# A decoder layer's attention stage: quantised rows and scale diagonals on GpSimd, a PSUM copy on VectorE, skip sums later

## The edit

For batches 2 to 7 the scaling and rounding of the rows and the two diagonals move from VectorE to GpSimd, behind the store of the normalised rows of an earlier batch; the rounding takes three passes there instead of VectorE's three instructions. Batch 1 keeps its rows on VectorE. The copy of the transposed rows moves from ScalarE to VectorE, ahead of the maxima of step 2. The sum over the skip products moves from before the scaling of the first q and k products to behind the statistics of the residual.

```diff
@@ -343,6 +343,7 @@
         stored = [sem("stored%d" % a) for a in range(4)]
         early_ready, early_added = sem("early_ready"), sem("early_added")
         parts_copied = sem("parts_copied")
+        prow_step = sem("prow_step")
         front_step, dve_waited, pool_waited = sem("front_step"), sem("dve_waited"), sem("pool_waited")
 
         W13_EARLY = 4
@@ -576,16 +577,47 @@
                 pool.wait_ge(xn_ready, j + 1)
                 pool.dma_start(x1[:, ds(j * TB, TB), :], xn[:, :, :]).then_inc(x1_stored, 16)
 
-            root1(0)
-            x1_store(0)
-            pool.wait_ge(ctx_in, 16)
-            pool.wait_ge(skip_in, 16)
-            pool.wait_ge(k_stored, 32)
-            with pool.Fori(2, B) as b:
+            def front_rows(i):
+
+                pool.wait_ge(fstep, i * 5)
+                pool.sem_inc(pool_waited, 1)
+                pool.wait_ge(rs_ready, i)
+                pool.sem_inc(pool_waited, 1)
+                for t in range(TB):
+                    last = nc.gpsimd.tensor_scalar(diag[:, t, :], ident[:, :], xinv[:, t:t + 1], SCALE ** 0.5,
+                                                   ALU.mult, ALU.mult)
+                last.then_inc(diag_ready, 1)
+                pool.wait_ge(xqT_ready, i)
+                pool.sem_inc(pool_waited, 1)
+                nc.gpsimd.tensor_tensor(xqf[:, :, :], x1[:, ds(i * TB, TB), :], xs.unsqueeze(2).to_broadcast([P, TB, D]),
+                                        ALU.mult).then_inc(prow_step, 1)
+                pool.wait_ge(prow_step, (i - 2) * 2 + 1)
+                pool.sem_inc(pool_waited, 1)
+                nc.gpsimd.tensor_scalar(xqf[:, :, :], xqf[:, :, :], MAGIC, 1.0, ALU.add,
+                                        ALU.mult).then_inc(prow_step, 1)
+                pool.wait_ge(prow_step, (i - 2) * 2 + 2)
+                pool.sem_inc(pool_waited, 1)
+                nc.gpsimd.tensor_scalar(xq[:, :, :], xqf[:, :, :], MAGIC, 127.0, ALU.subtract,
+                                        ALU.min).then_inc(xq_ready, 1)
+
+            def batch(b):
                 skip_products(b - 2, work_banks(b - 1, False, False))
                 skip_spread(b - 2)
                 root1(b - 1)
                 x1_store(b - 1)
+
+            front_rows(2)
+            root1(0)
+            x1_store(0)
+            front_rows(3)
+            pool.wait_ge(ctx_in, 16)
+            pool.wait_ge(skip_in, 16)
+            pool.wait_ge(k_stored, 32)
+            with pool.Fori(2, B - 2) as b:
+                batch(b)
+                front_rows(b + 2)
+            with pool.Fori(B - 2, B) as b:
+                batch(b)
             pool.wait_ge(oq_ready, B)
             skip_products(B - 2, epilogue, "x1T_before")
 
@@ -854,7 +886,6 @@
                     if q + 1 < STEPS or not final:
                         exps(b, q + 1)
                     if q == 0 and not final:
-                        rows_copy(b + 1, w)
                         act.wait_ge(w_free[w.side("qk", 3)], w.after("qk", 3))
                         scales_copy(b + 1, w)
                     if q == 1 and not first:
@@ -1045,7 +1076,7 @@
 
         @block.vector
         def _(dve):
-            fs = Steps(dve, fstep, 7)
+            fs = Steps(dve, fstep, 5)
 
             def quantise_scales(src, amax, sc, inv, wcol, st):
 
@@ -1085,6 +1116,11 @@
             def front_scales(i):
                 fs.begin(i - 1, 1)
                 fs.wait()
+                if not isinstance(i, int) or i > 2:
+
+                    dve.sem_inc(dve_waited, 1)
+                    dve.wait_ge(xq_ready, i)
+                    dve.sem_inc(dve_waited, 1)
                 fs.done(nc.vector.tensor_scalar(xamax, xamax, CLIP_EPS, None, ALU.max))
                 fs.wait()
                 fs.done(nc.vector.reciprocal(xs, xamax))
@@ -1092,10 +1128,17 @@
                 fs.wait()
                 fs.done(nc.vector.tensor_scalar(xs, xs, 127.0, None, ALU.mult))
 
-            def front_rows(i):
-
-                dve.wait_ge(xqT_ready, i)
-                quantise_rows(x1[:, ds(i * TB, TB), :], xs, xqf, xq, fs, xq_ready)
+            def second_rows():
+
+                dve.wait_ge(xqT_ready, 1)
+                dve.wait_ge(fstep, 5)
+                x0.begin(1)
+                for t in range(TB):
+                    x0.done(nc.vector.tensor_scalar(xqf[:, t, :], x1[:, TB + t, :], xs[:, t:t + 1], MAGIC, ALU.mult,
+                                                    ALU.add))
+                x0.wait()
+                nc.vector.tensor_scalar(xq[:, :, :], xqf[:, :, :], MAGIC, 127.0, ALU.subtract,
+                                        ALU.min).then_inc(xq_ready, 1)
 
             def front_diag(i):
 
@@ -1176,6 +1219,12 @@
                             maskb[:, 1 - t:2, :].rearrange("p x n -> p (x n)"), -1.0, NO_MINIMUM, ALU.add, ALU.min,
                             negmax[:, o:o + 1]).then_inc(negmax_ready, 1)
 
+            def rows_copy(i, w):
+                side = w.side("xqT", 0)
+                dve.wait_ge(xqT_ready, i + 1)
+                nc.vector.tensor_copy(xqT[:, :, :], bank_bf(WORK[side]).rearrange("p (c n) -> p c n",
+                                                                                  c=C)).then_inc(w_free[side], 1)
+
             os2 = Steps(dve, ostep, 7)
 
             def sums_recip(b):
@@ -1252,19 +1301,19 @@
                     dve.wait_ge(x_rest, 16)
                     front_maxima(1)
                     front_scales(1)
-                    front_rows(1)
+                    second_rows()
                     front_diag(1)
                     front_maxima(2)
                 front_qk(b, 3, w)
                 if not first:
                     attn_scale(b - 1, w)
                     attn_scales(b - 1, w)
+                if not final:
+                    rows_copy(b + 1, w)
 
                 maxima(b, 2)
                 if not first:
                     attn_rows()
-                if skips:
-                    skip_sum(b - 2)
                 if not final:
                     value_scales(w)
                     front_qk(b + 1, 0, w)
@@ -1276,6 +1325,8 @@
                     residual1(b - 1, 0, w)
                     residual1(b - 1, 1, w)
                     normalise1(b - 1, w)
+                if skips:
+                    skip_sum(b - 2)
                 if not final:
                     front_qk(b + 1, 1, w)
                 if first:
@@ -1292,11 +1343,8 @@
                     front_qk(b + 1, 2, w)
                 if not first:
                     normalise1_end(b - 1)
-                if not final and ahead > 0:
-                    front_rows(b + 2)
-                    front_diag(b + 2)
-                    if ahead > 1:
-                        front_maxima(b + 3)
+                if not final and ahead > 1:
+                    front_maxima(b + 3)
                 if first:
                     round_weights(3)
                     ws.end()
```

## What the kernel has to compute

```python
def _act_quant(x):
    s = 127.0 / jnp.clip(jnp.max(jnp.abs(x), axis=-1, keepdims=True), 1e-05)
    return jnp.clip(jnp.round(x * s), -128.0, 127.0) / s
def _bitlinear(x, w):      # wq: weights rounded to -1, 0, 1
    return jnp.einsum('bnc,oc->bno', xq, wq)
qkv = _bitlinear(x, w_qkv).reshape(B, N, 3, H, D)
q, k, v = (qkv[:, :, 0], qkv[:, :, 1], qkv[:, :, 2])
attn = jnp.einsum('bnhd,bmhd->bhnm', q, k) * SCALE
attn = jax.nn.softmax(jnp.where(causal, attn, NEG), axis=-1)
out = jnp.einsum('bhnm,bmhd->bnhd', attn, v).reshape(B, N, C)
x = _layernorm(x + _bitlinear(out, w_proj))
# then, in the convolution's stage, with kv the products of v and x2:
y = y + kv * skip
out = jnp.einsum('bhijl,bhil->bhjl', y, x1r)
```

## Baseline

| what | value |
|---|---|
| median of 3 runs | 716.03 us (715.24 to 718.29) |
| profiled execution, its span | 714.58 us, 712.8 us |
| busy over the span: TensorE, VectorE, ScalarE, GpSimd | 610.6, 558.6, 398.4, 373.8 us |
| idle of ScalarE before `probsT`, before `xqT`, 60 to 240 us | 8.3, 0.5 us |
| ScalarE's `rows_copy` (L800) | 1006 ns each |
| GpSimd idle before the skip spread (L569), 60 to 240 us | 32.7 us |
| starts of VectorE's maxima of steps 2, 3 and 4 in one batch | 156.22, 162.78, 168.85 us |
| starts of the maxima of step 1 in three batches | 149.94, 176.61, 203.19 us |

### Its profile

How to read it: one execution, slowest core, us unless ns; L and a number is a source line. 1 busy time by engine, 2 the same in 40 slices (tenths; PEclk the granted TensorE clock), 3 DMA queues, 4 the chain that set the end, 5 groups by cost and what they waited for, 6 DMA issues and landing times.

```text
span 712.8 us, 13693 instructions
## 1 busy us (share of the span) xinstructions
PE 610.6 (86%) x4226; PEld 431.2 (60%) x4226; DVE 558.6 (78%) x1341; ACT 398.4 (56%) x1068; POOL 373.8 (52%) x300
## 2 busy tenths in 40 slices
PE   0766989889889759889799999999688999999990
PEld 0445666666666537667577777777566764555430
DVE  3667898999997878999988787878877755666385
ACT  4798898999999922122112121222246872677443
POOL 1000032233232349889889999999514663455443
PEclk9898999999999969999899999999899999999996
DMA  8989989999997040184211232121209513454383
GB/s 341 387 272 300 291 225 161 171 177 153 181 178 135 7 163 13 61 169 141 66 66 66 68 131 66 66 83 60 83 6 200 149 69 116 146 163 141 128 290 122
DMA packets 68892, 103.60 MB, mean 145 GB/s; under 512 B 3888, under 2 KB 40752, under 8 KB 68336
## 3 DMA queue, kind: packets, MB, share of 16 engines
q1 hardware_dynamic: 58240, 83.77, 45.1%
q0 software_dynamic: 10608, 19.29, 11.3%
HBM read 91.99 MB, written 50.45 MB: 200 GB/s over the span
## 4 chain that ended last, share of the span: by engine, by line
PE 55%; DVE 23%; ACT 12%; issue 5%; DMA 2%; POOL 1%; SPq 0%; DVEq 0%; POOLq 0%; ACTq 0%
PE ps L1927 23%; PE ps L2151 5%; DVE probs L1174 4%; ACT probs L785 4%; PE ps L1929 3%; PE ps L1757 3%; PE ps L1766 3%; PE ps L2021 2%; PE ps L1723 2%; PE ps L2172 2%; DVE kvl L1379 2%; PE ps L1808 2%; PE ps L2195 1%; DVE prod L1387 1%; PE ps L2125 1%
## 5 line engine op out<-in xcount | busy, mean ns | idle before, releaser
L1927 PE MATMUL ps<-kvh,toep 128*128 128x512 f32 x576 | 154.9, 424 | 7.7 <-DVE prod L1387 6.2
L901 ACT ACTIVATE kvh<-kv 128x1024 fp32r<-128x1024 f32 x64 | 54.2, 847 | 173.6 <-POOL kv L606 172.3
L1927 PEld LDWEIGHTS ps<-kvh,toep 128*128 128x128 f32 x576 | 112.1, 195 | 47.1 <-issue 21.0
L606 POOL TENSOR_TENSOR kv<-x1T,ctxT 128x1024 f32 (+1 forms) x63 | 129.6, 2079 | 16.6 <-PE ps L1929 10.1
L785 ACT ACTIVATE probs<-probs,small 128x128 f32<-128x128 f32 (+1 forms) x256 | 112.4, 446 | 1.7 <-DVE small L1174 1.7
L1387 DVE TENSOR_TENSOR prod<-ps,ctxT 128x2048 f32<-128x2048 f32 x32 | 73.2, 2288 | 26.1 <-PE ps L1929 25.5
L1174 DVE CUSTOM_DVE_ANT_0 probs<-ps,maskb 128x128 f32<-128x128 f32 (+1 forms) x256 | 73.3, 352 | 13.3 <-PE ps L1757 12.7
L548 POOL TENSOR_TENSOR small<-small 128x2 f32<-128x2 f32 x7 | 5.0, 712 | 134.7 <-DVE small L1226 134.7
L1397 DVE TENSOR_REDUCE red<-prod 128x256 f32<-128x2048 f32 x32 | 73.2, 2286 | 2.3
L1927 PE MATMUL ps<-kvl,toep 128*128 128x512 f32 x288 | 71.0, 390 | 2.6 <-DVE kvl L1379 2.6
L1766 PE MATMUL ps<-ident,probs 128*128 128x128 f32 x384 | 56.3, 286 | 10.7 <-ACT probsT L794 7.8
(11 more groups left out here) (215 smaller groups left out, 1200.1 us busy)
## 6 DMA issues: line engine op xcount, KB each, us to landing
slot_dram<-kpad SPq DMA_DIRECT2D x1, 17476.0 KB, 143.8
toep_dram<-k_dram SPq DMA_DIRECT2D x1, 16384.0 KB, 67.8
toep<-toep_dram SPq DMA_DIRECT2D x16, 1024.0 KB, 5.3
w<-w_t POOLq DMA_DIRECT2D x3, 2048.0 KB, 16.1
slot_x<-slot_dram SPq DMA_DIRECT2D x39, 128.5 KB, 2.1
ctxT<-ctx_t SPq DMA_DIRECT2D x1, 4096.0 KB, 29.8
yg<-y_dram SPq DMA_DIRECT2D x16, 256.0 KB, 3.5
out<-orow SPq DMA_DIRECT2D x16, 256.0 KB, 2.1
```

Source lines behind the costliest of these rows:

```text
L606: nc.gpsimd.tensor_tensor(kv[:, s, mc:mc + 2, :].rearrange("p c (b j i) -> p (c b) j i", b=B, i=FI), over_i(filter_cols(x1T, h)[:, rows, : ...
L901: nc.scalar.activation(kvh[:, s, mc, :], kv[:, s, mc, :], ACT.Copy).then_inc(kvh_ready, 1)
L1927: nc.tensor.matmul(bank(s * C + lc), toep[:, q, k, part, block_], moving[:, s, mc, :], start=mc == 0 and part == 0 and not low, stop=low a ...
```

## A guess before measuring

Three engines were taken to share the limit of a 26.67 us attention batch, with latency eating the busy time saved. About 1.65 us lost in five batches, 8 us, less 2 us gained in the first two, gave +6 us: 722 us, range 711 to 731.

## On the chip

New time over old: 1.0391, so slower.

The changed kernel takes 742.58 us (median of four runs, 741.34 to 744.59) where the kernel before took 715.63 us (714.10 to 718.29) beside it: a ratio of 1.0391, 95% interval 1.0364 to 1.0418. It is slower by 27 us. The profiled execution took 741.34 us, its span is 739.2 us.

A forecast was written before the change was run, and what follows sets the result against it.

The forecast's parts named there:

- The side: Whole kernel: slower than before, chance 0.58, against 0.25 for faster and 0.17 for within half a per cent.
- the two places of the loss: Attention batches: quantised rows late from GpSimd, about 0.6 us, and the skip-product sum moved into VectorE's busy stretch, about 1.05 us.
- 1.65 us for each of five batches: Attention stage: predicted loss per batch from late rows and the moved sum together, 8 us in all.
- the late rows: GpSimd's quantised rows ready near 181.3 us, TensorE transposing at 180.46 us: TensorE waits, maxima of step 2 about 0.6 us later.
- The sum out of TensorE's shadow: VectorE between statistics and maxima of step 4, busy without a gap: the skip-product sum adds about 1.05 us per batch.
- The 2 us to be gained in the first two batches: First two attention batches, where the rows are not late: 2 us gained, set against the 8 us loss.
- the 2.05 us of work that it gave up: VectorE per batch: two roundings and the diagonal, 0.88 + 0.69 + 0.48 us, saved but turning into idle time.
- The copy: Transposed rows, ScalarE to VectorE: cost ScalarE 1.0 us and should cost VectorE about as much.
- The way to the other side: GpSimd makes rows in under 4 us, TensorE never waits, lighter VectorE and ScalarE give 1 us per batch: 710 us; faster 0.25.

## Review

### Why the prediction was wrong

The prediction said 722 us, 711 to 731; the kernel takes 742.58 us. The side was right, and so were the two places of the loss; the size was not: it had 1.65 us for each of five batches, and a batch takes some 31.5 us where it took 26.6 us. The main cause of the 27 us is that GpSimd hands over the quantised rows too late: TensorE waits 13.5 us for them in five batches and then runs for a while at the lower clock. The second part, 10 to 11 us, is the sum over the skip products at its new place, with the copy on VectorE.

- **The step that failed: the late rows were named and mis-sized.** The forecast let GpSimd finish the quantised rows 8.6 us after VectorE begins the normalised ones, with an estimate of 1.2 us for each of two scalar passes, which no row of the kernel before showed. It took 10.0 us: of those passes one takes 1.05 us and the other 3.64 us, while the product (1.89 us where 2.36 us was taken) and the way over the store came out somewhat shorter. The forecast put the maxima of step 2 later by 0.6 us; they came later by 3.2 us (13.32 us after the start of the normalised rows where it was 10.14 us). Of these, 2.3 us lie ahead of TensorE's transposes of the rows, for which it waited 2.84 us in such a batch, and 0.9 us behind their start. With the rows and diagonals put back on VectorE alone the kernel took 725.63 us, and with only these moved to GpSimd it took 734.01 us, 19.4 us over the kernel before: they carry 16 to 19 of the 27 us.
- **A second price of the wait was not in the sum.** Behind the wait TensorE's granted clock is 0.50 for some 3.5 us, which is 1.2 GHz, and the scores on the way to the maxima take 1.67 us where they took 0.9 us. With 36 idle transposes in the wait the clock stayed at 1.00 and the batch looked at took 30.19 us where it took 31.37 us; the median of that kernel, 740.53 us, is too spread to show it.
- **The sum out of TensorE's shadow: right in kind, short by the last batch.** The forecast was 1.05 us per batch. The stretch from the maxima of step 3 to the normalised rows grew from 9.89 to 10.94 us with the sum alone moved, so that step held. Counted over five batches it makes 5 us, but the kernel with the sum alone moved took 9.7 us more (723.35 us), with a wide interval (0.3 to 1.8%). Part of what is missing is the last batch, which took 26.7 us there where it took 23.5 us: the skip spread now stands just ahead of the inverse root and holds VectorE's addition to the variances for 1.78 us (0.17 us before). Another 3.2 us of the profiled execution lay ahead of the first moved sum and have another cause, which is open.
- **The 2 us to be gained in the first two batches did not come.** The first inverse root starts at 89.96 us, 89.81 us before, and the next batch already takes 31.4 us. VectorE was busy for 25.1 of the 26.6 us of a batch before and for 24.8 of 31.5 us after. So its idle time grew from 1.5 to 6.7 us, and the 2.05 us of work that it gave up are lost in that.
- **The copy: shorter than assumed, and not free.** It was taken to cost VectorE what it had cost ScalarE, 1.0 us; it takes 0.69 us. The sum and the copy together cost 11 us and the sum alone 9.7 us, a difference within the intervals. Yet with the rows on VectorE the way from the normalised rows to the maxima of step 2 takes 10.61 us with the copy moved too and 10.13 us with the sum alone moved, so the copy costs about 0.5 us of a batch there.
- **The way to the other side**, rows in under 4 us on GpSimd, did not arise: the four parts alone take 7.3 us (0.73 + 1.89 + 1.05 + 3.64).

What is left open: shortening GpSimd's chain by one pass cut TensorE's waits for the rows from 13.5 to 7.3 us, yet the kernel took 748.65 us, since its skip products then ran beside VectorE's small scalings and held them for over 2 us each. So moving the rows to GpSimd is shown to make most of the loss, and the chain's length to make the stretch of the batch in which it lies; that a shorter chain would win time back is not shown. Nor was GpSimd's order tried. By the kernel's waits the quantised rows need their scales, which VectorE had written by 185.26 us, and not the normalised rows; the two diagonals began at 188.14 us because the store, which waits for the normalised rows, stands ahead of them in GpSimd's program.

### What to carry to other kernels

Before work is moved to an idle engine, follow the result from the last thing it needs to the first engine that wants it, and price every pass there by a row of that very instruction: here 2 us of VectorE's work became 7.3 us on GpSimd, where TensorE had left some 5 us to spare (the rows were ready at 175.2 us and transposed near 180.4 us). Work that lies in the shadow of a wait for another engine costs little where it is; moved into a busy stretch, the sum of 1.20 us made that stretch 1.05 us longer. And a new stream of GpSimd instructions has to be laid beside VectorE's list, for a small VectorE instruction can wait for nearly a whole GpSimd instruction (2.34 us of a product of 2.35 us), and the trace shows it only as a long duration.

### What was not expected of the hardware

- GpSimd's pass with a subtraction and bf16 output takes 3.64 us over 1024 columns, and the one with addition, multiplication and f32 output 1.05 us. It stays at 3.64 us with the minimum replaced by a multiplication, and with the addition and the subtraction of the constant in one pass. A plain cast to bf16 over 128 columns takes 0.29 us, so the output type alone does not explain it; whether the subtraction does was not tried by itself. The Trainium skill has one-input operations on GpSimd at "roughly line-rate" ("GPSIMD Engine Reference", section "Engine selection"): the pass of 1.05 us, about one column per ns, agrees; the pass of 3.64 us does not, and the measurement decides.
- VectorE held by GpSimd: scalings of two columns took 2.34, 2.19, 1.78 and 0.91 us in place of 0.17 to 0.21 us, each ending within 0.03 us of a GpSimd instruction's end. Not every one is held: such a scaling took 0.17 us when it began 2.5 us after the start of GpSimd's pass of 3.64 us, and the next one stood until that pass ended.
